# Weights loaded as int32 by another queue for part of the feed-forward tiles, and two activation loads moved to the head

### What does this kernel compute?

```python
def _qlinear(x, wq, scale):                  # wq is int32, 0..255
    W = (wq.astype(jnp.float32) - 128.0) * scale[:, None]
    return jnp.einsum('bsd,hd->bsh', x, W)

# x: (4, 2048, 2048) float32; HID = 5632
x = x + attention(layernorm(x), w_aq, w_ak, w_av, w_ao)   # RoPE, causal, 4 groups of 4 heads of 128
h = layernorm(x)
gate = silu(_qlinear(h, wq_gate, s_gate))
up = _qlinear(h, wq_up, s_up)
x = x + _qlinear(gate * up, wq_down, s_down)
```

### What does the change do?

The gate weight tiles are loaded by SyncE's queue as int32 (8 KB per partition) where GpSimd's queue converted them to bf16 (4 KB); VectorE's subtraction of 128, which writes bf16, then reads int32. The up weights stay as they were. In the down stage the same is done to every second weight tile. Tiles get new places for this. The first two loads of x are issued ahead of the constants and tables.

```diff
-    wgbf = [at(f"b_wgbf{i}", 0 + 4 * i, [128, 2048], BF16) for i in range(2)]
-    wubf = [at(f"b_wubf{i}", 8 + 4 * i, [128, 2048], BF16) for i in range(2)]
...
+    wgbf = [at(f"b_wgbf{i}", 0 + 8 * i, [128, 2048], I32) for i in range(2)]
+    wubf = [at(f"b_wubf{i}", 16 + 4 * i, [128, 2048], BF16) for i in range(2)]
...
-    wdbf = [at(f"d_wdbf{i}", 0 + 4 * i, [128, 2048], BF16) for i in range(2)]
+    wdbf = [at("d_wdbf0", 0, [128, 2048], BF16),
+            at("d_wdbf1", 44, [128, 2048], I32)]
...
+    load(xst[0].ap(), dx[0:128, :], r_xst[0])
+    load(xst[1].ap(), dx[128:256, :], r_xst[1])
     pr.op("V", lambda e: e.memset(epsv.ap(), EPS), writes=[r_const])
     pr.op("V", lambda e: e.memset(epsv.ap()[:, 2:4], 0.0), writes=[r_const])
     load(ident.ap(), dident, r_const)
...
-    a1_load(0)
-    a1_load(1)
     a1_stats(0)
...
     def b1_loads(hc):
         rot = hc % 2
-        for (dsrc, dst, r_dst) in ((dwqg, wgbf, r_wgbf), (dwqu, wubf, r_wubf)):
+        for (dsrc, dst, r_dst, q) in ((dwqg, wgbf, r_wgbf, "Y"),
+                                      (dwqu, wubf, r_wubf, "Q")):
             src = dsrc[:, hc * 128:(hc + 1) * 128].rearrange(
                 "(mc p) h -> p mc h", p=128)
             load(dst[rot].ap().rearrange("p (mc h) -> p mc h", h=128), src,
-                 r_dst[rot], q="Q")
+                 r_dst[rot], q=q)
...
         load(wdbf[rot].ap().rearrange("p (hh m) -> p hh m", m=512), src,
-             r_wdbf[rot], q="Q")
+             r_wdbf[rot], q="Q" if rot == 0 else "Y")
```

More of the change, by code:

```diff
@@ L198, in build_nc @@
     x2ln1 = at("a_x2ln1", 132, [128, 2048], BF16)
-    wgbf = [at(f"b_wgbf{i}", 0 + 4 * i, [128, 2048], BF16) for i in range(2)]
-    wubf = [at(f"b_wubf{i}", 8 + 4 * i, [128, 2048], BF16) for i in range(2)]
-    WgT = [at(f"b_WgT{i}", 16 + 4 * i, [128, 2048], BF16) for i in range(2)]
-    WuT = [at(f"b_WuT{i}", 24 + 4 * i, [128, 2048], BF16) for i in range(2)]
-    gsil = at("b_gsil", 32, [128, 1024], F32)
+    wgbf = [at(f"b_wgbf{i}", 0 + 8 * i, [128, 2048], I32) for i in range(2)]
+    wubf = [at(f"b_wubf{i}", 16 + 4 * i, [128, 2048], BF16) for i in range(2)]
+    WgT = [at(f"b_WgT{i}", 24 + 4 * i, [128, 2048], BF16) for i in range(2)]
+    WuT = [at(f"b_WuT{i}", 32 + 4 * i, [128, 2048], BF16) for i in range(2)]
+    gsil = at("b_gsil", 40, [128, 1024], F32)
     guT = at("b_guT", 96, [128, HCN * 1024], BF16)
-    wdbf = [at(f"d_wdbf{i}", 0 + 4 * i, [128, 2048], BF16) for i in range(2)]
+    wdbf = [at("d_wdbf0", 0, [128, 2048], BF16),
+            at("d_wdbf1", 44, [128, 2048], I32)]
     wdsl = [at(f"d_wdsl{i}", 8 + 4 * i, [128, 2048], BF16) for i in range(2)]
```

### What does the profiler show before the change?

The page is one execution under the profiler, slowest core; times in us unless marked ns, Lnnn a source line. Parts: engine busy times, 40 slices in busy tenths (PEclk is TensorE's granted clock), DMA queues, the critical chain, the costliest instruction groups (busy, mean ns, idle before and its releaser), DMA issues.

```text
span 2535.4 us, 22917 instructions; the slowest of 8 cores (2506.4 to 2535.4 us)
## 1 busy us (share of the span) xinstructions
PE 1762.7 (70%) x8336; PEld 805.3 (32%) x8336; DVE 621.8 (25%) x1302; ACT 573.7 (23%) x765; POOL 187.3 (7%) x208
## 2 busy tenths in 40 slices
PE   0566646664555655553886888888888887695966
PEld 0233313332333333331442333333333333242422
DVE  0233334344443344430221111111111110202112
ACT  2243233214455544542331000000000000000000
POOL 1110000000000000000001111111111101011011
PEclk9888867885677667775997999999999998897978
DMA  8892020000000000007439566656656636465462
GB/s 133 110 144 79 33 75 34 34 0 1 1 1 1 1 1 1 1 1 182 153 116 97 51 66 67 60 57 67 66 54 64 67 34 116 92 93 107 59 124 59
DMA packets 271183, 158.36 MB, mean 62 GB/s; under 512 B 234464, under 2 KB 256992, under 8 KB 264672
## 3 DMA queue, kind: packets, MB, share of 16 engines
q0 software_dynamic: 259264, 102.77, 33.0%
q1 hardware_dynamic: 11808, 54.12, 7.1%
HBM read 226.08 MB, written 16.78 MB: 96 GB/s over the span
## 4 chain that ended last, share of the span: by engine, by line
PE 61%; DVE 13%; DMA 9%; issue 8%; ACT 8%; DVEq 1%; ACTq 0%; POOL 0%; POOLq 0%; SPq 0%
PE ps L843 26%; PE ps L898 12%; PE ps L384 6%; PE ps L509 5%; PE ps L776 4%; PE ps L614 3%; DVE a_PT L685 3%; ACT s_prow L644 3%; PE ps L710 3%; DMA out<-d_outst 2%; DMA a_stwao<-w_ao 2%; ACT a_PT L689 2%; PE ps L674 2%; DMA a_wakv<-w_av 2%; DMA d_wdbf<-wq_down_t 1%
## 5 line engine op out<-in xcount | busy, mean ns | idle before, releaser
L843 PE MATMUL ps<-a_x2lt,b_WgT 128*128 128x512 bf16 x1408 | 351.5, 413 | 106.5 <-DVE b_WgT L832 106.5
L898 PE MATMUL ps<-d_wdsl,b_guT 128*128 128x512 bf16 x1408 | 325.2, 393 | 87.2 <-DVE d_outst L920 62.3
L843 PE MATMUL ps<-a_x2lt,b_WuT 128*128 128x512 bf16 x1408 | 311.1, 379 | 0.0
L843 PEld LDWEIGHTS ps<-a_x2lt,b_WgT 128*128 128x128 bf16 x1408 | 144.7, 105 | 313.0 <-issue 181.0
L898 PEld LDWEIGHTS ps<-d_wdsl,b_guT 128*128 128x128 bf16 x1408 | 140.7, 100 | 271.7 <-issue 117.4
L384 PE MATMUL ps<-a_wakv,a_xlt 128*128 128x512 bf16 x512 | 148.7, 462 | 112.5 <-DVE a_xlt L337 72.2
L614 PE MATMUL ps<-a_KT,a_qT 128*128 128x512 bf16 (+1 forms) x320 | 125.4, 496 | 136.8 <-DVE a_PT L685 104.4
L855 DVE SCALAR_TENSOR_TENSOR b_guT<-ps,s_sut,b_gsil 128x1024 bf16<-128x1024 f32 x44 | 56.5, 1284 | 639.4 <-PE ps L843 639.4
L852 ACT ACTIVATE b_gsil<-ps,s_sgt 128x1024 f32<-128x1024 f32 x44 | 49.0, 1114 | 685.0 <-PE ps L843 685.0
L843 PEld LDWEIGHTS ps<-a_x2lt,b_WuT 128*128 128x128 bf16 x1408 | 137.9, 98 | 166.0
L509 PE MATMUL ps<-a_waq,a_xlt 128*128 128x512 bf16 x512 | 125.7, 411 | 78.5 <-DVE a_xlt L337 78.5
(11 more groups left out here) (84 smaller groups left out, 1273.1 us busy)
## 6 DMA issues: line engine op xcount, KB each, us to landing
b_wgbf<-wq_gate_t POOLq DMA_DIRECT2D x44, 512.0 KB, 6.7
b_wubf<-wq_up_t POOLq DMA_DIRECT2D x44, 512.0 KB, 8.8
d_wdbf<-wq_down_t POOLq DMA_DIRECT2D x44, 512.0 KB, 5.6
a_xst<-x_kv SPq DMA_DIRECT2D x16, 1024.0 KB, 5.3
a_waq<-w_aq POOLq DMA_DIRECT2D x16, 512.0 KB, 7.2
a_xst<-x_own SPq DMA_DIRECT2D x8, 1024.0 KB, 4.9
a_stwao<-w_ao SPq DMA_DIRECT2D x8, 1024.0 KB, 6.0
a_xstb<-x_own SPq DMA_DIRECT2D x8, 1024.0 KB, 6.8
```

Source lines behind the costliest of these rows:

```text
L843: WT=WT, boff=boff: e.matmul(bank(seta + boff + piece), WT[rot].ap()[:, mc * 128:(mc + 1) * 128], x2lt.ap()[:, mc * 1024 + piece * 512: mc ...
L898: pr.op("T", lambda e, hc=hc, hh=hh, t=t, rot=rot: e.matmul(bank(t), guT.ap()[:, hc * 1024 + t * 128: hc * 1024 + (t + 1) * 128], wdsl[rot ...
```

### What were the times without the change?

| | |
|---|---|
| median time, 2 runs | 2539.06 us (2537.52 to 2540.59) |
| profiled execution: time / span of its slowest core | 2536.99 us / 2535.4 us |
| spans of the 8 cores | 2506.4 to 2535.4 us |
| busy: PE, DVE, ACT, POOL | 70%, 25%, 23%, 7% |
| granted TensorE clock, both dies | 0.838, 0.839 |
| software queue / hardware queue | 102.77 MB in 259264 packets / 54.12 MB in 11808 packets |

### What did the forecast say?

The prediction took TensorE, with a pause before each pass, to set the pace in the gate and up stage, not the loads. From 2539 us, 23 for dequantization plus 8 for the clock minus 7 for loads gave 2563 us, range 2543 to 2603.

### Did it help?

The kernel now needs 0.63% more time.

The changed kernel took 2557.23 us (median), the kernel before 2540.1 us beside it: ratio 1.0063, 95% interval 1.0052 to 1.0075, so about 16 us slower. The profiled execution took 2555.76 us, with a span of 2554.2 us on its slowest core. Executions of both kernels in which the clock of a die fell further are left out of the ratio.

A forecast was written before the change was run, and what follows sets the result against it.

The forecast's parts named there:

- The longer dequantization on the path: Gate and up stage: the four-byte gate dequantization takes 1.22 us, 0.54 us more, 43 times, 23 us more.
- The clock: Gate matmuls: longer pauses let the clock fall in 5 more of 44 passes, 8 us more, at most 34 us.
- The loads: First loads of both feed-forward stages and one at a block's edge land earlier, together some 6 us less.
- The early loads of x: Kernel start: issuing x early gives almost nothing, since TensorE still needs the whole of `wakv`; 1 us less.

### Why was the prediction right in the sum and wrong in two of its steps?

The forecast was 2563 us with a range of 2543 to 2603; the kernel took 2557.23 us, 0.63% more than before. Of its four terms one was right as a local cost, two had the wrong sign and in part cancelled one another, and one was too small to matter.

A pass is one of the 44 rounds of the gate and up stage: TensorE pauses for the dequantized gate weights, then runs 32 matmuls on them, the gate half, and 32 on the up weights.

**The main cause.** The kernel is slower because weight loads that TensorE waits for now share the DMA engines with loads that are not yet needed. One software queue had delivered the tiles in the order in which they were wanted. With two queues, the first gate tile took 17.15 us to land instead of 9.29 on the slowest core (13.4 instead of 8.3 on average over all cores), and the tiles awaited at the three edges between the down stage's column blocks took 10.7 us on average instead of 8.2. When the changed kernel was made to wait for each such load before it issued the next, its queues and types unchanged, the time fell to 2536.97 us, 0.31% under the kernel before; the first gate tile then landed in 5.5 us and the tiles at the edges in 8.0 us on average. With the gate weights alone moved the kernel took 2550.39 us (ratio 1.0026 to the kernel before), with the down weights alone 2551.52 (1.0034). Two smaller parts are not the sharing: the first gate tile is also issued some 3 us later, behind two small scale loads of its new queue, and the stretch behind the last matmul is 2.1 us longer, which ordering the loads didn't mend and whose cause no run shows.

**The longer dequantization on the path (forecast 0.54 us for each of 43 passes, 23 us).** This was right as a local step: int32 takes 1217 ns where bf16 took 684, and TensorE's pause before a pass went from 2.21 to 2.74 us. The Trainium skill (VectorE: DVE Perf Modes, the tier table) states 1227 ns for an fp32 source in SBUF; this trace agrees, with 1217 and 1227 ns for int32. But the passes didn't get longer by it, as the next step shows. In the down stage the prediction put the longer dequantization at nothing, since it runs under matmuls; that held but at one of the three edges, where the awaited tile is itself int32 and 0.5 us of it lies on the path.

**The clock (forecast 8 us more).** This step failed, with the wrong sign. I reasoned that longer pauses let the clock fall more often. It fell less often: in 11 or 12 of 44 passes instead of 23 or 24, which made the gate matmuls 25.2 us shorter and paid for the 23 us of pause; the granted clock over the 44 passes rose from 0.94 to 0.98. The passes took 749.8 us where they had taken 749.7. An extra VectorE operation that lengthened the pause by 0.53 us in the kernel before, with no load changed, did the same: 12 or 13 slow passes and 2544.38 us, a ratio of 0.9997 (0.9982 to 1.0011). So the pause itself did it. The mean pass was 17.07 to 17.10 us before and 17.07 to 17.15 us after the change. The slow passes come in a steady rhythm, about one in two with the shorter pause and one in four with the longer. A pass at full clock takes 16.2 us with the shorter pause and 16.7 with the longer, and a slow one 1.7 and 1.4 us more, which brings both means to 17.1. Why the rhythm shifts so that the mean stays, no run shows, and nothing in the rows of the kernel before foretold it. The Trainium skill (TensorE: Matmul & The Clock Gate, Part 1) states that only a half and a full level exist and that recent activity chooses between them. The traces agree on the levels: their records of the granted clock hold 0.5 and 1.0 alone, and a gate half of 6.90 us has a mean of 1.00, one of 8.60 us a mean of 0.80.

**The loads (forecast 6 us less).** The prediction had the first loads of both feed-forward stages and one at a block's edge land earlier. This step failed as well, with the wrong sign: I priced a second queue as help for each load and didn't ask which load it would run beside. TensorE's wait for the first gate tile grew by 7.2 us, and the down matmuls took 7.7 us more, with a load of 2.4 us more at each of three edges; the first load of the down stage took 12.4 us on average where it had taken 11.7, which is within the scatter. The Trainium skill (DMA: Bandwidth & Descriptors, Queues, rings and completion order) states that each DMA engine takes turns between the queues that have work; that the first gate load took 17.15 us beside others and 5.5 us alone agrees.

**The early loads of x (forecast 1 us less).** Alone they gave a ratio of 0.9997 (0.9984 to 1.0009), so nothing that the time resolves. The key and value matmuls still wait for all of the eight chained `wakv` loads; their first started 2.6 us sooner on average in the three kernels with x early than in the five without, so the term may be 2 to 3 us and not 1.

The forecast 23 + 8 - 7 = 24 us thus stood for a measured sum, by stretches, of 0.1 us in the passes, 7.2 before the first gate matmul, 1.1 + 7.7 + 2.1 at the start of the down stage, in it and behind it, and 3.0 us less before the first key and value matmul with 1.5 more between it and the feed-forward stages: 16.7 us. The 1.1 and the 1.5 are within the scatter of single executions. That the time lay in the range is luck, owed to two errors of opposite sign. With the clock's step alone put right, 25 us given back instead of 8 added, the sum would have been 2530 us, below the range and on the wrong side of the kernel before.

### What carries over to other kernels?

Before moving a load to another queue, look at which loads will then run at once, and at the places where TensorE waits for one of them: a single queue also keeps an order, and here, before the first gate matmul and at the block edges, that order was worth more than the second queue. The order can be kept with two queues, by making each load wait for the one before it: here this turned 0.63% of loss into 0.31% of gain. Where a stage repeats a pause before each pass, count the slow and the fast passes before pricing a change of the pause, since a small change may be taken back by the clock and a larger one may cost twice its length. A forecast that lands by terms that cancel should be checked term by term.

### What did the runs show of the hardware that had not been expected?

The number of slow passes isn't monotone in the length of the pause before each pass, and the cost is far from proportional to it. With 2.21 us, 23 or 24 of 44 passes ran their gate matmuls partly at the lower clock (8.6 us on average, granted clock 0.80 in one of them); with 2.74 us, 11 to 13 did; with 3.81 us, 43 or 44 did, at 9.6 us on average (0.72 in one). The mean pass took 17.07 to 17.10, 17.07 to 17.16 and 20.37 to 20.48 us, so 0.53 us more of pause in each pass cost nothing and 1.6 us more cost 145 us in all. Where between 2.74 and 3.81 us it turns wasn't measured.
